# Attention with the values stationary in four strips of 32 columns and four buffers of transposed probabilities

**Trace summary.** How to read it: one execution, slowest core, us unless ns; L and a number is a source line. 1 busy time by engine, 2 the same in 40 slices (tenths; PEclk the granted TensorE clock), 3 DMA queues, 4 the chain that set the end, 5 groups by cost and what they waited for, 6 DMA issues and landing times. The chain is left out here.

```text
span 3646.4 us, 55683 instructions
## 1 busy us (share of the span) xinstructions
PE 2822.8 (77%) x20305; PEld 2381.4 (65%) x20368; DVE 1928.0 (53%) x3138; ACT 1767.9 (48%) x3686; POOL 1376.6 (38%) x740
## 2 busy tenths in 40 slices
PE   1598868888888869950999946599999984399990
PEld 1497735666666658950888844488888874288880
DVE  7753228888888975450333345455555644133323
ACT  1343438888888955310544412355655641244430
POOL 7110039888888951026333143000000003613317
PEclk9798979999999989955999977799989985699995
DMA  6112643222332311043222256544434434322326
GB/s 223 58 40 66 202 86 77 57 63 69 74 82 71 72 58 41 30 162 113 79 92 88 66 162 207 135 97 84 98 84 88 94 83 144 109 77 79 96 66 184
DMA packets 288898, 351.64 MB, mean 96 GB/s; under 512 B 29733, under 2 KB 230222, under 8 KB 286004
## 3 DMA queue, kind: packets, MB, share of 16 engines
q1 hardware_dynamic: 272708, 313.60, 30.9%
q0 software_dynamic: 12288, 31.60, 2.8%
q10 hardware_dynamic: 3696, 3.67, 0.3%
HBM read 234.11 MB, written 116.40 MB: 96 GB/s over the span
## 5 line engine op out<-in xcount | busy, mean ns | idle before, releaser
L909 POOL TENSOR_TENSOR mam_dBu<-mam_Bq,mam_dtu 128x1024 f32<-128x1024 f32 x256 | 603.2, 2389 | 38.1 <-DVE mam_h L1070 18.8
L1070 DVE TENSOR_TENSOR_SCAN mam_h<-mam_dA_ps,mam_h_last,mam_dBu 128x512 f32<-128x512 f32 x384 | 466.1, 1265 | 63.7 <-ACT mam_dA_ps L969 40.2
L1167 PE MATMUL mam_hT_ps<-g_ident,mam_h 128*128 128x128 f32 x2048 | 331.5, 298 | 74.6 <-ACT mam_hT L982 71.8
L1167 PEld LDWEIGHTS mam_hT_ps<-g_ident,mam_h 128*128 128x128 f32 x2048 | 273.1, 196 | 164.2 <-ACT mam_hT L982 119.0
L969 ACT ACTIVATE mam_dA_ps<-mam_dt,g_neg_A 128x512 f32<-128x512 f32 x512 | 364.4, 712 | 20.1 <-DVE mam_h L1070 18.9
L1610 ACT ACTIVATE expert_hid_high<-expert_h_ps,expert_b 128x512 fp32r<-128x512 f32 x256 | 176.1, 688 | 371.0 <-PE expert_h_ps L95 353.2
L982 ACT COPY mam_hT<-mam_hT_ps 128x512 f32<-128x512 f32 x512 | 307.3, 601 | 63.7 <-PE mam_hT_ps L1167 63.5
L2188 ACT ACTIVATE att_probs<-att_S_ps,att_shift 128x256 f32<-128x256 f32 x512 | 235.7, 474 | 173.3 <-DVE att_shift L2093 173.3
L1293 POOL TENSOR_TENSOR route_rstd<-route_mv,g_minus_half 128x4 f32<-128x4 f32 x16 | 19.4, 1214 | 788.0 <-DVE route_mv L1319 788.0
L99 DVE TENSOR_TENSOR expert_hid_low<-expert_h_ps,expert_hid_high 128x512 fp32r<-128x512 f32 x256 | 177.1, 692 | 236.6 <-ACT expert_h_ps L1610 236.6
L93 PE MATMUL expert_y_ps<-expert_w_high,expert_hid_high 128*128 128x256 f32 x1024 | 287.9, 281 | 0.0
(11 more groups left out here) (292 smaller groups left out, 7113.6 us busy)
## 6 DMA issues: line engine op xcount, KB each, us to landing
mam_Bq<-bc_T SPq DMA_DIRECT2D x32, 1024.0 KB, 12.6
att_Kw<-k_parts SPq DMA_DIRECT2D x128, 256.0 KB, 5.0
proj_T<-inp_o SPq DMA_DIRECT2D x16, 1024.0 KB, 6.2
slots<-g_zeros SPq DMA_DIRECT2D x32, 512.0 KB, 7.6
expert_w<-in_fc_T_dram SPq DMA_DIRECT2D x16, 1024.0 KB, 6.8
expert_x<-slots SPq DMA_DIRECT2D x32, 512.0 KB, 5.2
expert_w<-in_fc_dram SPq DMA_DIRECT2D x16, 1024.0 KB, 9.4
done<-expert_y SPq DMA_DIRECT2D x32, 512.0 KB, 3.2
```

Source lines behind the costliest of these rows:

```text
L909: nc.gpsimd.tensor_tensor(dBu[b // 2 % NB][:], Bq[q][:, m:m + 2, :], dtu[:, k:k + 1, :].to_broadcast([P, 2, BLK]), ALU.mult)\
L1070: nc.vector.tensor_tensor_scan(h[U % NH][:, m, :], dA_ps[b % NA][:], dBu[b // 2 % NB][:, m % 2, :], first, ALU.mult, ALU.add).then_inc(s[" ...
L1167: t = nc.tensor.transpose(hT_ps[e % NP][:, j * P:(j + 1) * P], flat[:, tile * QS + j::NTB], g["ident"][:])
```

**Starting point.**

| | before |
|---|---|
| median of 3 runs | 3642.09 us |
| profiled execution | 3648.19 us, span 3646.4 us |
| busy in the span: TensorE, its weight loads, VectorE, ScalarE, GpSimd | 77%, 65%, 53%, 48%, 38% |
| mean granted clock of TensorE | 0.879 of full speed |
| product with the values (line 2293), TensorE | 2048 records, 250.1 us, mean 264 ns |
| transposes of the strided probabilities (line 2303), wait in the stage | 22.5 us, for ScalarE's copy |

**Computes.**

```python
q, k, v = jnp.split(jnp.einsum('btc,dc->btd', x, w_qkv), 3, axis=-1)      # 16 heads of 16 each
attn = jnp.einsum('bhqd,bhkd->bhqk', q, k) * HEAD_DIM ** (-0.5)
mask = causal & ((jnp.abs(rows - cols) <= 128) | (cols % 64 == 0))
attn = jax.nn.softmax(jnp.where(mask[None, None], attn, -jnp.inf), axis=-1)
out = jnp.einsum('bhqk,bhkd->bhqd', attn, v).transpose(0, 2, 1, 3).reshape(B, T, C)
return jnp.einsum('btc,dc->btd', out, w_out)                              # x = x + this
```

**Patch.** The values are laid out with 17 columns a head, 16 of values and one of ones, so that the product also gives the denominators; the sums over the exponentials on ScalarE and VectorE go. The values of a head (with the first columns of the next head, 32 in all) are stationary, and the transposed probabilities, 128 columns, move; four heads write four strips of 32 partitions of the result. The product is issued after every second group of heads, for two groups at once, from four buffers instead of two. The result now has the queries along its columns: VectorE copies it out, TensorE transposes it (four transposes), and the normalisation reads that. The normalisation moves to the last group of the next tile, and the projection to the tile after that, with the output on the other bank. The loop over tiles on TensorE is unrolled.

```diff
 def take_v(i, b):
-    nc.vector.tensor_copy(qkv["v"][:, bass.ds(i * TPB + (b + 1 + 2 * m), 2), :], v_ps[m][:])
+    nc.vector.tensor_copy(value_rows(qkv["v"])[:, bass.ds(i * TPB + (b + 1 + 2 * m), 2), :, 0:HD],
+                          v_ps[m][:].rearrange("p t (h d) -> p t h d", h=HEADS))
...
-        PT = [r.sb(f"PT{b}", [P, 2, GH, P]) for b in range(2)]
+        PT = [r.sb(f"PT{gr}", [P, 2, GH, P]) for gr in range(NGR)]
+        OU = r.sb("OU", [P, NGR, P])
...
-            def denominators(t, p):
...
+            def take_O(t):
+                dve.wait_ge(s["O_ready"], t + 1)
+                wait(dve, "O_flat", t)
+                nc.vector.tensor_copy(OU[:], O_ps[:]).then_inc(s["O_taken"], 1)
             def normalise(t):
-                dve.wait_ge(s["O_ready"], t + 1)
-                dve.wait_ge(s["dens"], t + 1)
+                dve.wait_ge(s["O_flat"], t + 1)
+                nc.vector.reciprocal(rden[:], sums[:, :, HD]).then_inc(s["rdens"], 1)
...
 # VectorE, in a tile
-                        denominators(t - 1, 1 - p)
-                    if gr == 1 and not is_first(t):
-                        normalise(t - 1)
-                    if gr == 3 and not is_first(t):
-                        output(t - 1)
+                    if gr == 3 and not is_first(t):
+                        normalise(t - 1)          # ahead of take_PT0(t, 2)
+                        if not is_first(t, 2):
+                            output(t - 2)         # in group 0
+                    if gr == 1 and not is_first(t):
+                        take_O(t - 1)
...
 # ScalarE
-                                         bias=shift[:, hh:hh + 1], scale=0.25,
-                                         accum_out=den[p][:, hh:hh + 1])
+                                         bias=shift[:, hh:hh + 1], scale=0.25)
...
 # TensorE, product with the values
-                for c in range(2):
+                for gr, c in ((gr - 1, 0), (gr - 1, 1), (gr, 0), (gr, 1)):
                     for h in range(GH):
-                        m = nc.tensor.matmul(O_ps[:, hh * HD:(hh + 1) * HD], PT[gr % 2][:, c, h, :],
-                                             qkv["v"][:, bass.ds(t + (b + c), 1), hh * HD:(hh + 1) * HD]...,
+                        m = nc.tensor.matmul(O_ps[h * STRIP:(h + 1) * STRIP, gr, :],
+                                             qkv["v"][:, bass.ds((t + (b + c)) * VROW + (gr * GH + h) * VW, STRIP)],
+                                             PT[gr][:, c, h, :],
...
+            def flatten_O(t, taken):
+                pe.wait_ge(s["O_taken"], t + 1)
+                pe.wait_ge(s["PT1_taken"], taken)
+                for gr in range(NGR):
+                    m = nc.tensor.transpose(T_ps[1][:, gr * P:(gr + 1) * P], OU[:, gr, :], g["ident"][:])
...
 # TensorE, in a tile
                     if gr == 1 and not is_first(t):
                         turn_strided(t - 1)
+                    if gr == 0 and not is_first(t, 2):
+                        turn_O(t - 2, t * NGR - 1)
                     if gr == 3 and not is_first(t):
-                        turn_O(t - 1, False)
+                        flatten_O(t - 1, t * NGR + 2)
                     if turned:
                         turn_P(turned[0], turned[2], 0)
-                    if gr == 3 and not is_first(t):
-                        project_out(t - 1)
-                    if used:
+                    if used and gr % 2:
                         gather_V(*used)
                     if gr == 1 and not is_first(t):
                         gather_strided(t - 1, prev_b)
                     if turned:
                         turn_P(turned[0], turned[2], 1)
+                    if gr == 0 and not is_first(t, 2):
+                        project_out(t - 2, t * NGR)
...
-                with pe.Fori(0, QT // 2 - 1) as i:
+                for i in range(QT // 2 - 1):
```

More of the change, by code:

```diff
@@ L1715, in _ @@
                                                    op0=ALU.mult, op1=ALU.add).then_inc(added, 1)
+VW, STRIP = HD + 1, P // 4
+VROW = HEADS * VW
 SPAD = SEQ + P
@@ L1723, with value_rows @@
 NGR = HEADS // GH
+def value_rows(v):
+    return v[:, 0:BATCH * (QT + 1) * VROW].rearrange("p (t h w) -> p t h w", h=HEADS, w=VW)
 def qkv_block(nc, g, a, qkv, x_in, done_dram, x_out, q_parts, k_parts):
@@ L1793, in _ @@
         def _(pool):
+            nc.gpsimd.memset(value_rows(qkv["v"])[:, :, :, HD], 1.0).then_inc(padded, 1)
+            nc.gpsimd.memset(qkv["v"][:, BATCH * (QT + 1) * VROW:], 0.0).then_inc(padded, 1)
             for b in range(BATCH):
-                nc.gpsimd.memset(qkv["v"][:, b * (QT + 1), :], 0.0).then_inc(padded, 1)
+                nc.gpsimd.memset(value_rows(qkv["v"])[:, b * (QT + 1), :, 0:HD], 0.0).then_inc(padded, 1)
             def fetch(i):
@@ L1813, in _ @@
                     fetch(i + 2)
-            pool.wait_ge(padded, BATCH)
+            pool.wait_ge(padded, BATCH + 2)
         @block.vector
@@ L1826, in take_v @@
                     dve.wait_ge(v_full, NV * i + m + 1)
-                    nc.vector.tensor_copy(qkv["v"][:, bass.ds(i * TPB + (b + 1 + 2 * m), 2), :], v_ps[m][:])\
-                        .then_inc(v_taken, 1)
+                    nc.vector.tensor_copy(value_rows(qkv["v"])[:, bass.ds(i * TPB + (b + 1 + 2 * m), 2), :, 0:HD],
+                                          v_ps[m][:].rearrange("p t (h d) -> p t h d", h=HEADS)).then_inc(v_taken, 1)
             def combine(i, p, half):
@@ L1964, in attend_block @@
         Ks = [r.sb(f"Ks{b}", [P, KD, HPB, NSTR]) for b in range(BATCH)]
-        vrows = [r.sb(f"vrows{b}", [P, NGR, GH * HD]) for b in range(BATCH)]
-        Vs = [r.sb(f"Vs{b}", [P, NGR, GH * HD]) for b in range(BATCH)]
+        vrows = [r.sb(f"vrows{b}", [P, NGR, GH, VW]) for b in range(BATCH)]
+        Vs = [r.sb(f"Vs{b}", [P, NGR, GH, STRIP]) for b in range(BATCH)]
         top_s = r.sb("top_s", [P, HEADS])
@@ L1970, in attend_block @@
         shift = r.sb("shift", [P, HEADS])
-        den = [r.sb(f"den{b}", [P, HEADS]) for b in range(2)]
-        den_s = r.sb("den_s", [P, HEADS])
         rden = r.sb("rden", [P, HEADS])
@@ L1984, in attend_block @@
         T_ps = [r.ps(f"T_ps{b}", [P, BLK]) for b in range(2)]
-        O_ps = r.ps("O_ps", [P, BLK])
+        O_ps = r.ps("O_ps", [P, NGR, P])
         names = ("w_in vrows_in Ks_ready Vs_ready q_ready zeroed Ss_ready S_ready top_s_ready shift_s_ready "
                  "tops shifts exp_done str_shifted str_exp str_turned PTs_taken turned0 turned1 PT0_taken "
-                 "PT1_taken PV_done O_ready sums dens on_ready O_turned OT_taken out_ready o_ready xr_in "
+                 "PT1_taken PV_done O_ready O_taken O_flat rdens on_ready O_turned OT_taken out_ready o_ready xr_in "
                  "stored").split()
@@ L2005, in all_tiles @@
                 tile(b * QT, 0, b)
-                with eng.Fori(0, QT // 2 - 1) as i:
+                if b == 0:
+                    tile(1, 1, 0)
+                    tile(2, 0, 0)
+                with eng.Fori(1 if b == 0 else 0, QT // 2 - 1) as i:
                     tile(i * 2 + (b * QT + 1), 1, b)
@@ L2009, in all_tiles, with is_first @@
                 tile(b * QT + QT - 1, 1, b)
-        def is_first(t):
-            return isinstance(t, int) and t == 0
+        def is_first(t, n=1):
+            return isinstance(t, int) and t < n
         def is_last(t):
@@ L2042, in _ @@
                     for h in range(2):
-                        dst = vrows[b][c * NSTR + h:(c + 1) * NSTR:2, :, :].rearrange("p g d -> p (g d)")
-                        sp.dma_start(dst, qkv["v"][h * SPARSE:h * SPARSE + 1, b * (QT + 1) + 1:(b + 1) * (QT + 1), :])\
-                            .then_inc(s["vrows_in"], 16)
+                        dst = vrows[b][c * NSTR + h:(c + 1) * NSTR:2].rearrange("p g h w -> p (g h w)")
+                        rows = qkv["v"][h * SPARSE:h * SPARSE + 1, (b * (QT + 1) + 1) * VROW:(b + 1) * (QT + 1) * VROW]
+                        sp.dma_start(dst, rows.rearrange("p (t c) -> p t c", c=VROW)).then_inc(s["vrows_in"], 16)
+            sp.dma_start(xr[:], x_in[0:P, :]).then_inc(s["xr_in"], 16)
             def tile(t, p, b):
@@ L2049, in tile @@
                     load_qk(t + 1, 1 - p, b + 1 if isinstance(t, int) and t % QT == QT - 1 else b)
[L2050 to L2053, removed]
+                if not is_first(t, 2):
+                    sp.wait_ge(s["o_ready"], t - 1)
+                    sp.dma_start(xr[:], x_in[bass.ds((t - 1) * P, P), :]).then_inc(s["xr_in"], 16)
+                    sp.dma_start(x_out[bass.ds((t - 2) * P, P), :], o[:]).then_inc(s["stored"], 16)
             all_tiles(sp, tile)
+            sp.wait_ge(s["o_ready"], LAST)
+            sp.dma_start(xr[:], x_in[LAST * P:NT * P, :]).then_inc(s["xr_in"], 16)
+            sp.dma_start(x_out[(LAST - 1) * P:LAST * P, :], o[:]).then_inc(s["stored"], 16)
             sp.wait_ge(s["o_ready"], NT)
@@ L2063, in _ @@
```

(119 more changed lines are left out.)

**Predicted.** TensorE was taken to bound the attention stage: less work plus grown waits give 15.9 us a tile, 509 us for 32 against about 650, 141 less, with 3 to 5 given back: 3506 us, 8 times in 10 between 3465 and 3560.

**Effect.** Change in run time: -2.6%.

The changed kernel takes 3552.15 us (median of four runs, 3549.57 to 3555.16), against 3643.74 us for the kernel before on the same chip: 92 us less; the ratio of the means is 0.9742 (95% interval 0.9718 to 0.9765). The profiled executions have spans of 3549.9 and 3646.4 us.

What follows compares the result with a forecast made beforehand.

Steps and rivals of the forecast that it cites:

- TensorE set the time of the stage before: Attention stage: TensorE sets the time, busy for 618.62 of 644.00 us; VectorE and ScalarE for some 358.
- The mean of 20.3 us a tile: Attention stage before the change: a tile of 128 queries averages about 20.3 us over 32 tiles, 19.0 at full clock.
- The work that goes, 4.8 us a tile: TensorE, product with the values: 7.4 us becomes 2.2, added transposes cost about 0.45; work falls from about 18.4 to 13.6.
- The estimate of 1.1 us for a pair of groups: Product with the values: 32 records issued at once take 1.1 us, twice a tile, strips side by side as in Mamba.
- ScalarE and VectorE near 11 us a tile and no bound of their own: ScalarE loses 16 accumulator reads of 205 ns; VectorE swaps a 676 ns sum for a copy estimated as long.
- The waits, 1.6 us for the strided transposes and 0.6 us for the normalisation: TensorE: strided transposes wait 1.6 us for ScalarE's copy, before 0.6 to 0.85; normalisation adds 0.6 us behind VectorE's maxima.
- Start and drain, 3 to 5 us given back: Ends of the attention stage: a later drain and start give back 3 to 5 us of the saving.
- The strongest way to the other side, no overlap and 3650 us,: Product with the values: strips do not overlap, handshakes stall every group, a tile stays at 20.5 us: 3650 us.

**Why the time fell by 92 us and not by 138.**

**The main cause.** The kernel is faster since the products of four heads, each on its own 32 columns of the array, run side by side: 16 products take 1.08 us where 8 took 1.86, 2.2 us of product in a tile instead of 7.4. With the same products issued head by head, so that neighbours share a strip, and all else as in the changed kernel, the 16 took 2.46 us and the kernel 3635 us, 83 us above the changed one and 0.4% below the one before. The Trainium skill, TensorEngine Tiling (Array Packing), section "Key Properties", says that different tiles of the array can run weight loads and matmuls in parallel; the 1.08 us against 2.46 us agree. The Trainium skill's TensorE: Matmul & The Clock Gate, section "Wait — 56ns, not 53.3ns?", gives about 25 ns as the least distance from the start of one matmul to the start of the next; the trace agrees, as the 32 records, 1.08 us with 0.273 us (the median record) for the last of them, start (1.08 - 0.273)/31 = 0.026 us apart, 26 ns.

**TensorE set the time of the stage before: right.** It was busy for 618.62 of 644 us. The mean of 20.3 us a tile that the forecast set against its own is right too, 20.28 by the starts of the tiles.

**The work that goes, 4.8 us a tile: right.** Counted by the idle time of the weight loads, the tile before has 19.00 - 1.44 = 17.6 us of work and the tile after 17.04 - 4.30 = 12.7 us, 4.8 less. The estimate of 1.1 us for a pair of groups, taken from the same shape in the Mamba stage, measured 1.08.

**ScalarE and VectorE near 11 us a tile and no bound of their own: right for ScalarE, half right for VectorE.** ScalarE is busy for about 10 us a tile. The accumulator reads put back, 16 a tile, left the time where it was (3548.9 against 3552.2 us). VectorE is busy for 354.87 of 558 us, so it is no bound by its busy time; but with its maximum over half the elements, a kernel that no longer gives the reference's output, the time was 3497 us, 55 less. What counts is not its load but that the maximum (1.2 us), the shift and the copies behind it lie one after the other between TensorE's instructions.

**The waits, 1.6 us for the strided transposes and 0.6 us for the normalisation: the step that failed.** The forecast had TensorE at 13.6 us of work and 2.2 us of waiting, and wrote their sum, 15.8, as 15.9 us a tile. The wait at the strided transposes did not grow, it went to zero: ScalarE's copy ended at 2612.44 us and TensorE came to them at 2612.93, just after a wait of its own. That this hold-up is why it no longer waits fits the rows, but no run tests it. The wait for the normalisation was there, 0.59 us by the weight loads. Two that the forecast did not name came up. The strided scores of the next tile wait 1.52 us (1.73 by the weight loads), since they write the bank that VectorE still reads for this tile, behind the maximum of its last group. The projection waits 0.88 us by the weight loads for VectorE's copy out of the bank that it now writes. With 0.32 us before a transpose and 0.24 + 0.17 + 0.17 + 0.20 us of small gaps that is 4.30 us, 2.1 us a tile above the forecast; 0.9 us of it was made good by work that had been counted too high at both ends (18.4 and 13.6 for 17.6 and 12.7). At 17.04 us the tile is 1.1 us longer than forecast, 36 us in 32 tiles. The tiles at the full clock take 17.38 us on average, 11 us more in all, most of it longer waits of the projection (0.88 instead of 0.68 us) and for the normalisation (0.45 instead of 0.35) than in the tile counted. Together that is 47 us, and the forecast time was too low by 46.

**Start and drain, 3 to 5 us given back: not seen.** The first tile began 4 us earlier and the drain was 9 us shorter, 26 us before at a clock of 0.57 and 17 us after at 0.90. Against it stand 8 us that the clock still took from the tiles. With both counted, 55 us less some 17, the sum comes within 10 us of the 46, and 5 of these are the difference between the two profiled executions (96.5 us) and the medians (92).

**Why these waits are so long: the pairs.** The product for two groups at once fills groups 1 and 3 and leaves 0 and 2 short, and the strided scores and the projection come right behind short groups. With the product issued for each group alone these waits were 0.81 instead of 1.55 us and 0.49 instead of 0.88 on average, the one for the normalisation 0.89 instead of 0.45, and the kernel took 3530 us, 22 less, 14 of them at the full clock and 8 by a clock that no longer fell. So this part of the change worked against it. The gaps of 0.17 us before the strips and 0.20 us behind stand at the changes between the whole array and the strips: the Trainium skill's TensorEngine Tiling (Array Packing), section "Key Properties", says that a change of the tiling mode drains the engine, and it is the place where the rows have them. One group at a time doubles these changes and is still faster.

**The clock: not in the sum, and it helped.** The forecast set a tile at the full clock, 15.9 us, against the mean before, 20.3 us, and so took it without a word that the losses of the clock would vanish. They nearly did: 1.1 us a tile before, 0.25 after, 26 of the 92 us. Without these 26 us the kernel would have stood near 3578 us, an estimate, and above the forecast's 3560: that the time fell inside the range is in part luck. Why the clock fell less is open. A lower share of busy time (96% to 83%) does not explain it: with the product after every group TensorE was busy for 87% of the stage (462.86 of 535 us) at a clock of 1.00, with the strips in sequence for 87% at 0.96, and with the maximum over half the elements for 90% (439.22 of 488 us) at 1.00.

**The strongest way to the other side, no overlap and 3650 us,** did not come about; the run with the products head by head shows about what it would have been (3635 us, though in that order the 16 products still overlap in part, 2.46 us for an estimated 3.4).

**What to carry to other kernels.**

Where a product has many stationary columns and few moving ones, turn it round: make the small operand stationary in strips of 32 columns and issue neighbours to different strips; the same products in the wrong order lose nearly all of it. When the busiest engine loses a quarter of its work, write down for every instruction that is left what it waits for and how much work of the same engine stands ahead of it, and spread what is left evenly over the steps instead of bundling it. And compare tiles at the same granted clock: more than a quarter of this gain was the clock.

**What the runs showed of the hardware that was not expected.**

- TensorE's granted clock fell to its lower level in the middle of dense work: 0.56 over 14 us in which the engine was busy for 13.97 us, after 14 us with 13.15 busy. The busy share does not order the kernels: 96% had 0.93, 90% 1.00, 87% 0.96 or 1.00, and 83% 0.98.
- Sixteen products, four in each strip before the next strip, took 2.46 us, less than the 3.4 us that had been estimated for strict sequence. How the engine overlaps them is open.
- The reads of ScalarE's accumulator, 203 ns each, made ScalarE busy for 42 us more in the stage (their records add up to 99 us) and cost no time at all when put back.
